# Two centrings moved from GpSimd to VectorE, and other filler products on TensorE, in a two-layer attention kernel

## The edit

Both halves of the centred copy are made by VectorE, the one that GpSimd made now right behind x_hi's first half; `centre_first` and its calls are gone. The products of `keep_clock` take a 128 by 128 tile of zeros as both operands, which VectorE sets at its start, and no longer the loaded averages; their numbers change, and the first of them no longer wait for that load.

```diff
-CLOCK = ((7, 1, 3), (2, 1, 3))
+CLOCK = ((22, 2, 4), (5, 2, 4))
+FILL = 128
...
+        self.idle_set = sem("idle_set")
...
+        self.idle = self.turned[:, 0:FILL]
...
-def centre_first(nc, pool, t, S):
-    pool.wait_ge(S.mean_copied, 1)
-    nc.gpsimd.tensor_scalar(t.centred[:, 0, :], t.x[:, 0, :], t.means[:, 0:1], None, ALU.subtract).then_inc(S.centred0, 1)
...
         for _ in range(products):
-            nc.tensor.matmul(t.banks[0][0:CH, 0:2 * CH], t.averages[:, 0, :], t.averages[:].rearrange("p a c -> p (a c)"),
-                             start=True, stop=True)
-
+            nc.tensor.matmul(t.banks[0][:, 0:FILL], t.idle, t.idle, start=True, stop=True)
+
+    pe.wait_ge(G.idle_set, 1)
+    keep_clock(clock[0])
     pe.wait_ge(G.averages_loaded, 16)
-    keep_clock(clock[0])
     pe.wait_ge(S.moments_ready, 1)
...
     nc.vector.tensor_scalar(t.x_hi[:, 0, :], t.x[:, 0, :], t.means[:, 0:1], t.rstd[:, 0:1], ALU.subtract, ALU.mult).then_inc(S.x_hi0, 1)
+    nc.vector.tensor_scalar(t.centred[:, 0, :], t.x[:, 0, :], t.means[:, 0:1], None, ALU.subtract).then_inc(S.centred0, 1)
     if "high" in hooks:
         hooks["high"]()
...
         pool.wait_ge(G.k_fixed, 4)
-        centre_first(nc, pool, t, S[0])
         pool.wait_ge(W[0].w_loaded, weight_loads(io[0]))
...
-        pool.wait_ge(S[0].x_new, NHALF)
-        centre_first(nc, pool, t, S[1])
         repeat_q(nc, pool, t, S[1])
...
+        nc.vector.memset(t.idle, 0.0).then_inc(G.idle_set, 1)
         nc.vector.memset(t.eps[:], GN_EPS)
```

More of the change, by code:

```diff
@@ L1168, in program @@
             for layer in range(LAYERS):
-                if layer:
-                    pool.wait_ge(S[0].x_new, 2 * NC2 * NHALF)
-                centre_first(nc, pool, t, S[layer])
                 repeat_q(nc, pool, t, S[layer])
```

## The program it belongs to

```python
def _gn(v, G=32, eps=1e-05):
    B_, H_, W_, C_ = v.shape
    g = v.reshape(B_, H_, W_, G, C_ // G)
    m = jnp.mean(g, axis=(1, 2, 4), keepdims=True)
    s = jnp.var(g, axis=(1, 2, 4), keepdims=True)
    return ((g - m) / jnp.sqrt(s + eps)).reshape(v.shape)

# _L0_conv_ref, the attention of a layer
qkv = x.reshape(b, n, dim) @ qkv_w + qkv_b
attn = jnp.einsum('bqc,bkc->bqk', q * SCALE, k)
# + rel_h[..., :, None] + rel_w[..., None, :]
attn = jax.nn.softmax(attn, axis=-1)
out = jnp.einsum('bqk,bkc->bqc', attn, v)
return out @ proj_w + proj_b

x = x + _L0_conv_ref(_gn(x), ...)
x = x + _L1_conv_ref(_gn(x), ...)   # qkv with low-rank adapters added
```

## Where the time went without the edit

| what | before |
|---|---|
| device time, median of 3 | 334.72 us (334.69 to 336.0) |
| the profiled execution's own time | 334.3 us |
| its span on the slowest core (core 5) | 332.4 us |
| PE busy | 306.9 us (92%) |
| ACT busy | 236.0 us (71%) |
| DVE busy | 158.3 us (48%) |
| POOL busy | 46.4 us (14%) |
| PE on the chain that ended last | 83% |
| granted clock, 12 to 30 us | 1.00 |
| granted clock, 34 to 58 us | 0.50 |
| granted clock, 168 to 172 us | 0.93 |
| granted clock, 172 to 176 us | 0.50 |
| granted clock, 176 to 180 us | 0.72 |
| granted clock, 180 to 188 us | 1.00 |

### Profiler output for the unedited kernel

One profiled execution on the slowest core, in us unless ns is written; L12 is line 12 of the kernel. 1 busy time (PEld: TensorE's weight loads), 2 busy tenths in 40 slices (PEclk: granted clock), 3 DMA queues, 4 the chain that ended last, 5 costly groups with the idle time before them and its releaser, 6 DMA issues.

```text
span 332.4 us, 4169 instructions; the slowest of 8 cores (327.8 to 332.4 us)
## 1 busy us (share of the span) xinstructions
PE 306.9 (92%) x1563; PEld 160.9 (48%) x1563; DVE 158.3 (48%) x257; ACT 236.0 (71%) x273; POOL 46.4 (14%) x48
## 2 busy tenths in 40 slices
PE   5799999999999999999979899599999999999990
PEld 4578985433433333333237898333333333333320
DVE  2888634413393436460685964441716161814060
ACT  1357534799699999999345754489999999999910
POOL 6935103040130000000032410300000000000000
PEclk9998555999999999999987855599999999999997
DMA  7316886588393959500000678656869696930011
GB/s 169 80 23 109 209 118 118 162 166 123 69 127 65 145 74 141 80 2 0 0 1 7 105 175 169 96 188 92 114 99 117 98 119 100 124 53 2 0 47 55
DMA packets 14265, 31.08 MB, mean 93 GB/s; under 512 B 3320, under 2 KB 5176, under 8 KB 14240
## 3 DMA queue, kind: packets, MB, share of 16 engines
q1 hardware_dynamic: 12416, 24.68, 48.5%
q0 software_dynamic: 1712, 6.01, 5.5%
q10 hardware_dynamic: 112, 0.07, 0.1%
HBM read 7.94 MB, written 6.03 MB: 42 GB/s over the span
## 4 chain that ended last, share of the span: by engine, by line
PE 83%; DMA 4%; ACT 4%; DVE 3%; SPq 1%; issue 1%; POOL 1%; ACTq 0%
PE scores L612 33%; PE acc L623 29%; PE scores L600 5%; PE scores L558 5%; PE scores L639 4%; DMA q<-split 2%; PE acc L568 2%; PE acc L600 2%; ACT q_parts L739 2%; DMA x<-in_x 2%; ACT probs_ring L777 1%; PE scores L722 1%; PE acc L1019 1%; DVE q L858 1%; DVE probs_ring L854 1%
## 5 line engine op out<-in xcount | busy, mean ns | idle before, releaser
L777 ACT ACTIVATE probs_ring<-scores 128x1024 f32<-128x1024 f32 x192 | 185.9, 1022 | 31.7 <-PE scores L612 31.7
L612 PE MATMUL scores<-q,k 128*128 128x512 f32 x384 | 117.6, 430 | 5.2 <-DMA q<-split 4.4
L612 PEld LDWEIGHTS scores<-q,k 128*128 128x128 f32 x384 | 67.0, 194 | 93.1 <-issue 40.1
L623 PE MATMUL acc<-probs_ring,v 128*32 128x512 f32 x768 | 103.5, 611 | 1.3 <-ACT probs_ring L777 1.3
L896 DVE CAST q<-q 112x2048 fp32r<-112x2048 f32 x36 | 43.9, 1274 | 36.7 <-DMA q<-split 13.5
L901 DVE STREAM_TRANSPOSE turned<-acc 128x512 f32<-128x512 f32 x12 | 8.6, 716 | 88.2 <-PE acc L623 88.2
L623 PEld LDWEIGHTS acc<-probs_ring,v 128*32 128x32 f32 x768 | 15.2, 108 | 37.5 <-issue 32.0
L558 PE MATMUL scores<-q,split 96*128 96x512 f32 x72 | 22.1, 476 | 2.5 <-DVE q L858 1.3
L600 PE MATMUL scores<-q_parts,tables 96*128 96x192 f32 x96 | 21.0, 391 | 1.3 <-issue 0.9
L600 PEld LDWEIGHTS scores<-q_parts,tables 96*128 96x128 f32 x96 | 20.3, 312 | 1.6 <-issue 1.0
L558 PEld LDWEIGHTS scores<-q,split 96*128 96x128 f32 x72 | 17.0, 239 | 7.8 <-issue 1.8
(11 more groups left out here) (83 smaller groups left out, 177.8 us busy)
## 6 DMA issues: line engine op xcount, KB each, us to landing
q<-split SPq DMA_DIRECT2D x24, 256.0 KB, 5.7
scratch_h<-q POOLq DMA_DIRECT2D x8, 640.0 KB, 6.7
q<-scratch_h SPq DMA_DIRECT2D x80, 64.0 KB
k<-late SPq DMA_DIRECT2D x36, 128.0 KB, 7.8
q<-q_parts SPq DMA_DIRECT2D x12, 256.0 KB, 7.0
q<-q_parts SPq DMA_DIRECT2D x12, 128.0 KB, 7.4
q<-q SPq DMA_DIRECT2D x16, 64.0 KB
x<-in_x SPq DMA_DIRECT2D x4, 192.0 KB, 4.9
```

Of the source, the lines that this page charges most:

```text
L612: last = nc.tensor.matmul(dst[:, half(n)], t.k[p % 2][:, e, bass.ts(KEY_TILES[s], 128)], t.q[p % 2][:, KEY_TILES[s] % VARIANTS, e, half(n) ...
L623: last = nc.tensor.matmul(t.acc[p % 2][VW * m:VW * (m + 1), :], t.v[:, p, KEY_TILES[s], HD * e:HD * e + VW], probs[:, e, half(n)], start=( ...
L777: nc.scalar.activation(t.probs[n % P_RING][:, e, :], score_buffer(t, m)[:], ACT.Exp, bias=-SHIFT).then_inc(S.exp_done, 1)
```

## On the chip

Faster: a run takes 0.93% less time than it did.

The changed kernel took 332.20 us (median of 11 runs, 330.48 to 333.79) against 334.86 us for the kernel before (334.25 to 336.21, 11 runs): 2.66 us less, ratio 0.9907 with a 95% interval of 0.9885 to 0.9928. The ratio is taken over all runs and not from the two medians, whose quotient is 0.9921. The profiled execution took 330.48 us, the least of the 11, with a span of 328.7 us on its slowest core (core 5 again).

What follows compares the result with a forecast made beforehand. The fast path was taken as a TensorE chain whose two heads wait for group statistics, then the 36 projection products. Gains of 1.3 us (first layer) and 2.2 us (second) sum to 3.5 us: predicted 331.2 us, range 328.8 to 335.2.

Steps and rivals of the forecast that it cites:

- Second layer, VectorE's part: Second layer's head: x_hi0 ends near 172.5 us instead of 174.05, the x_lo pieces near 175.9 instead of 176.9.
- Its reason: Second layer's head: VectorE's centring takes 1.55 us beside GpSimd's, while the same operation and shape alone takes 0.74 us.
- Second layer, the clock: Second layer's head: ends near 177.8 at half speed, near 176.3 if fillers hold the clock; 1.3 to 2.8 us gained.
- The extra cost of the fillers between the statistics: Second layer's head: two 128-column products cost more than one of 192, perhaps 0.4 us off the gain.
- the step that failed: First layer's head: faster clock takes first twelve products from 5.5 to some 3.5 us; 1.3 gained, between 2 gained and 1.5 lost.
- The way to the other side: First layer: clock stays low, 22 fillers take 15 us, delay about 5 us, giving 337.5 us; chance of slower overall 0.10.

## Looking back

### Why the prediction was right in size and sign, and where it missed

The prediction was 331.2 us, 3.5 us less than before, 2.2 us of it from the second layer's head and 1.3 us from the first's; 332.20 us was measured, 2.66 us less than before and inside the range of 328.8 to 335.2. A head is the stretch from TensorE's product of the group means to ScalarE's first q_parts, the first result made from the twelve products that lead the 36 for q and k. Times of heads are medians of the eight cores of one profiled execution.

**Main cause.** Most of the gain is made in the head of the second layer: 8.63 us before, 6.89 us after, 1.74 us, beside 2.66 us gained by the whole kernel. VectorE and GpSimd had stood in each other's way there, and VectorE now does both centrings alone. The move of the centring is the larger part of it: the kernel before with only the move had 6.94 us in that head and a ratio to before of 0.9945 (0.9924 to 0.9967), while with only the new fillers it had 7.81 us and 0.9983 (0.9967 to 0.9999). With both it was 0.9907 (0.9885 to 0.9928), an interval that just meets that of the move alone. What the fillers add to the move is not in the median (6.94 to 6.89) but in the slowest cores: with the move alone the clock still fell on four cores, and the slowest head took 8.44 us; with both, no core took over 6.90 us, and the metric is the slowest core.

**Second layer, VectorE's part: right.** It was forecast that x_hi's first half (the rounded part of x normalised), freed of GpSimd, would end 2.8 us after the means' product, and the four pieces of the rest, x_lo, 6.2 us after it, with q_parts at 6.6 us. Measured on core 5: 2.77, 6.30 and 6.89 us. The term for this layer was 2.2 us; the median gained 1.74. Core 5, the slowest and the one that the forecast had read, gained 2.48.

**Its reason: right for two cores, another for six.** The forecast read one core, where VectorE's centring took 1.55 us beside GpSimd. On six of eight cores VectorE's centring had run undisturbed (0.74 us) and GpSimd's had taken 3.47 us instead of 2.84, and x_lo had waited for it (1.32 us on core 1). At a clock held at 1.00, with only the fillers changed, this wait alone kept the head at 7.81 us. Either way the move removes it. That the number came out on those six cores was luck.

**Second layer, the clock: left open, now shown.** The forecast allowed for both outcomes, 1.3 us at half speed and 2.8 us if the fillers held the clock, and its 2.2 us lay between. With the change the granted clock stayed at 1.00 on all eight cores; with the old fillers and the move it did so on four; with the second layer's fillers taken out it fell to 0.50 on all eight and the head took 8.16 us. "TensorE: Matmul & The Clock Gate" of the Trainium skill, in the section "What's actually happening", says that a clock gate sets the array's clock to half or full rate by how busy TensorE has been; the granted clock of 0.50 and 1.00 in these runs agrees.

**The extra cost of the fillers between the statistics: wrong, it was nothing.** 0.4 us was put down for two products of 128 columns in place of one of 192 between the product of the means and that of the variance. From the one to the other core 5 took 1.14 us before and 1.11 us after: after them TensorE waited for VectorE anyway.

**First layer: the step that failed.** 1.3 us of gain was forecast, all of it from the clock: the first twelve products should have gone from 5.5 to 3.5 us. The head's median went from 9.95 to 9.63 us, and a second run with the same code in this layer had 10.30 us, so that no gain is shown. On core 5 the twelve products took 5.53 us as before; at the median they went from 5.52 to 4.78 us, and the first of them came 0.53 us later, where the forecast had it start about where it did. The fillers did raise the clock: on core 5 the first 22 took 7.84 us, where 10 us were feared, and were done before the means. But nothing had been put down for what follows. The clock fell again on seven of eight cores, on three of them before the last filler had run and on four later, in or behind a hole: TensorE idles 1.6 to 2.4 us (2.44 us on core 5) while VectorE makes x_hi, the moved centring (1.48 us beside GpSimd) and the weight cast. With eight more fillers in that hole the twelve products took 3.07 to 3.78 us on every core, against 3.77 to 5.53 us with the change as it is, and the head 8.96 us instead of 9.63: on three cores the clock then never fell, on five it fell before the hole and was back ahead of the first product. Why it falls early on some cores and not on others stays open. The same forecast had said that the centring stands ahead of the weight split there, and had not joined this to the clock.

**The way to the other side did not come.** The forecast's strongest case for a slower kernel was that the clock stays low and a new filler costs as much as an old one, 0.68 us. On core 5 new fillers followed each other by 0.43 us until the clock rose, and four took 1.14 us at full speed, 0.285 us each.

**What stays open.** The medians also show 0.72 us less between the second layer's tables and its scores (23.34 to 22.62), a stretch that ends with a wait for a DMA, and 0.43 us more from its scores to the end. No experiment aimed at either. The first goes with the move and with the even cores: with the change they take 21.6 to 22.0 us there, against 23.2 to 24.6 us before, while the odd cores stay at 23.3 to 23.7 us. All five other variants that have the move show it on the even cores (21.5 to 22.6 us, but for one core of one run with 23.98), and the one with the fillers alone does not (23.3 to 24.3 us). Through which wait the move does this isn't shown. How much of it reaches the metric isn't shown either: the slowest core of the changed kernel was an odd one in all 11 runs.

### What to carry to other kernels

Where two elementwise operations run on VectorE and GpSimd over the same stretch, one of them stretches. Which one differs by core and went by a hundredth of a microsecond in their starts here, so look at all cores before naming the wait that ends last. Where one engine can do both in the time that GpSimd needs for one (0.74 us twice against 2.84 to 3.47 us), put them there and place the one needed later behind what releases TensorE.

Fillers are worth what the products right behind them gain: they should reach up to the first real product, for here a clock raised early was mostly lost again (on seven of eight cores) before those products were done. Beside the move their worth was in the slowest core rather than in the median.

### What the runs showed of the hardware

Of two centrings of the same shape (96 by 1,024, fp32) that start within 0.2 us of each other on VectorE and GpSimd, either can be the one that stretches, and the order of their starts decides. The kernel before and the one with only new fillers have 32 such pairs, two on each core. In the ten where VectorE began 0.106 to 0.109 us after GpSimd, VectorE took 1.54 to 1.55 us instead of 0.74 and GpSimd 2.84 to 2.85 us. In the other 22, where VectorE began at most 0.094 us after it or was first, VectorE took 0.74 us and GpSimd 3.28 to 3.47 us. "SBUF — State Buffer" of the Trainium skill, in the section "SBUF: two separate sides", says that when VectorE works in a mode that needs two ports, or has two inputs in SBUF, the two engines share a port pair that the one that starts first holds for its whole instruction while the other fully blocks. That the order decides agrees, if GpSimd's record begins some 0.1 us before it takes the ports (an estimate, from the gap between 0.094 and 0.106 us). In the second case the length is near: GpSimd took up to 0.63 us longer, most of VectorE's 0.74. The first case does not agree: on core 5 GpSimd started at 170.64 and ended at 173.48, VectorE started at 170.75 and was done at 172.30, so it was slowed and not blocked. The measurement decides.

The windows of the profile read a granted clock of 1.00 from the start of a run, though TensorE works at half speed then: with no fillers in the first layer they read 1.00 from 8 to 23 us on every core, yet core 5 took 5.53 us for the twelve products that took 5.49 us at a recorded 0.50 in the second layer (172.33 to 177.82 in the run with the move alone) and 3.78 us at full speed with waits for x_lo (15.63 to 19.41 in the first layer with eight more fillers). Nor was the kernel before at full speed all the way from 12 to 30 us, as its windows read: on core 5 its first twelve products took 5.52 us, and the first rise on record there is at 21.3 us. At the start of a kernel the clock is better read from durations.

The clock fell in the second layer before the change without a long idle stretch: on core 5 it was 0.86 from 170 to 172 us, when TensorE was busy 1.77 of 2 us, and the longest idle time of TensorE between the fillers and the means' products had been 0.87 us.
